# A routed layer on one core: rows that carry their token number, scattered back to token order

### Which function is being tuned?

```python
x = layernorm(x + attention(x))            # 16 heads of 16, softmax over heads
score = softmax(einsum('btd,ed->bte', x, Wg))
val, idx = top_k(score, 2); val = val / (val.sum(-1) + 1e-9)
comb = (one_hot(idx, 8) * val[..., None]).sum(-2)
out = 0
for e in range(8):
    a, b = split(einsum('btd,hd->bth', x, W1[e]) + b1[e])
    g = a * sigmoid(b)                      # 512 wide
    out = out + (einsum('bth,dh->btd', g, Wo) + bo) * comb[..., e:e+1]
x = layernorm(x + out)
```

### What was edited?

- The rows are kept in the core's memory (`x1`, all 32 tiles) and the store and reload by `x1_dram` is gone. Each row has two more numbers, its destination row in `routed_g` (token number, plus 4096 for the second choice) and its weight; it is sent to `routed_x` once with those of its first choice, and a slot later, after a small GpSimd copy, with those of its second.
- The statistics of the first layer norm move from VectorE to ScalarE (two passes with accumulation, and two one-column operations). The load of the transposed input is issued a slot earlier.
- In the expert stage VectorE multiplies by the weight with the gate, and GpSimd scatters the products to `routed_g` in token order; SyncE stored them in block order before. VectorE also adds the output bias to `x1` there, and `wo` is split into bf16 halves.
- The last stage loads a tile's two products with one plain DMA, adds them on GpSimd, and multiplies in bf16 halves (three products). The final scale and shift move from VectorE to ScalarE.

```diff
 # SyncE, stage one
-                t, jt, live, past = tile_of(m, j, -2, steady)
+                t, jt, live, past = tile_of(m, j, -3, steady)
                     sp.dma_start(xt[:, jt % GT], d["xT"][t]).then_inc(xt_in[jt % GT], 16)
-                    sp.wait_ge(x1_ready, t + 1)
-                    sp.dma_start(x1_dram[t], x1[:, jt]).then_inc(x1_stored, 16)
-                    sp.wait_ge(x1_stored, 16 * (t + 1))
 # ScalarE, stage one (VectorE: bn_stats, bn_aggr and the addition of eps are gone)
+                    act.activation(junk[:], res[:, b], ACT.Copy, accum_out=xsum[:]).then_inc(ln_step, 1)
+                    act.activation(neg_mean[:, b:b + 1], xsum[:], ACT.Copy, scale=-1.0 / D).then_inc(ln_step, 1)
+                    act.activation(junk[:], res[:, b], ACT.Square, bias=neg_mean[:, b:b + 1], accum_out=sqsum[:]).then_inc(ln_step, 1)
+                    act.activation(veps[:, b:b + 1], sqsum[:], ACT.Identity, bias=eps[:], scale=1.0 / D).then_inc(ln_step, 1)
 # GpSimd, stage one
-                        for s in range(TOPK):
-                            pool.indirect_dma_start(routed_x, bass.IndirectOffsetOnAxis(ap=posi[:, k, n, s:s + 1], axis=0),
-                                                    x1[:, k * GT + n], None).then_inc(scattered[n], 16)
+            def send(t, s):
+                q, n = divmod(t, GT)
+                pool.indirect_dma_start(routed_x, bass.IndirectOffsetOnAxis(ap=posi[:, q % 2, n, s:s + 1], axis=0),
+                                        x1[:, t], None).then_inc(sent[s][n], 16)
+            def send_second(t):
+                pool.wait_ge(sent[0][t % GT], 16 * (t // GT + 1))
+                pool.tensor_copy(x1[:, t, D:XW], second[:, t]).then_inc(id_set, 1)
+                send(t, 1)
...
 # stage two: VectorE, then GpSimd
-                    dve.tensor_tensor(grow[:, jb], lin[:], sig[:, jb], ALU.mult).then_inc(g_ready, 1)
+                    dve.scalar_tensor_tensor(out=grow[:, b % 4], in0=lin[:], scalar=xrow[:, b % 6, D + 1:XW], in1=sig[:, jb],
+                                             op0=ALU.mult, op1=ALU.mult).then_inc(g_ready, 1)
+                    if b % 2 == 1 and b // 2 < T:
+                        dve.scalar_tensor_tensor(out=x1[:, t, 0:D], in0=bo[:], scalar=csum[:, t:t + 1],
+                                                 in1=x1[:, t, 0:D], op0=ALU.mult, op1=ALU.add).then_inc(biased, 1)
-                    pool.tensor_tensor(xsplit[:, jb, 1], xrow[:, jb], xsplit[:, jb, 0], ALU.subtract).then_inc(x_lo_done, 1)
+                    pool.tensor_tensor(xsplit[:, jb, 1], xrow[:, b % 6, 0:D], xsplit[:, jb, 0], ALU.subtract).then_inc(x_lo_done, 1)
+                    pool.tensor_copy(row_id[:, b % 6:b % 6 + 1], xrow[:, b % 6, D:D + 1]).then_inc(row_id_set, 1)
+                b, jb, live, past = block_of(m, j, 4, steady)
+                    pool.wait_ge(g_ready, b + 1)
+                    pool.indirect_dma_start(
+                        routed_g, bass.IndirectOffsetOnAxis(ap=row_id[:, b % 6:b % 6 + 1], axis=0),
+                        grow[:, b % 4], None).then_inc(g_out[b % 4], 16)
...
 # stage three: SyncE, GpSimd, TensorE, ScalarE
+                    sp.dma_start(yg[:, jt], routed_g[0:N * TOPK].rearrange("(s t p) n -> t p s n", s=TOPK, p=P)[t]).then_inc(gathered[jt], 16)
-                        pool.indirect_dma_start(
-                            yg[:, jt, s], None, routed_g,
-                            bass.IndirectOffsetOnAxis(ap=pick[:, k, n, s:s + 1], axis=0)).then_inc(gathered[jt], 16)
+                    pool.tensor_tensor(mixed_g[:, jt % 2], yg[:, jt, 0], yg[:, jt, 1], ALU.add).then_inc(mixed, 1)
+                    for gg, w in ((gt_hi, wo_hi), (gt_lo, wo_hi), (gt_hi, wo_lo)):
+                        for c in range(CH):
+                            mm = pe.matmul(wo_bank[jt % 2][:, 0:D], gg[:, jt % 2, c * P:(c + 1) * P], w[:, c],
+                                           start=(n == 0), stop=(n == 3 * CH - 1))
+                    act.copy(gt_hi[:, jt % 2], gt_bank[jt % 2][:]).then_inc(gt_hi_done, 1)
+                        act.activation(o3[:, k, n], res3[:, k, n], ACT.Identity, bias=shift3[:, k, n:n + 1],
+                                       scale=rstd3[:, k, n:n + 1]).then_inc(out_ready, 1)
 # stage three: VectorE
-                    dve.scalar_tensor_tensor(out=mixed_g[:, jt % 2], in0=yg[:, jt, 1], scalar=comb[:, bass.ds(t, 1), 1],
-                                             in1=yg[:, jt, 0], op0=ALU.mult, op1=ALU.add).then_inc(mixed, 1)
+                    dve.tensor_tensor(gt_lo[:, jt % 2], gt_bank[jt % 2][:], gt_hi[:, jt % 2], ALU.subtract).then_inc(gt_lo_done, 1)
```

More of the change, by code:

```diff
@@ L29 @@
 NC = D // P
+XW = D + 2
 H, DH = 16, 16
@@ L44 @@
 ROWS = ZROW + (NB - USED) * BR
+PADS = E + NB - USED
+G_ROWS = N * TOPK + PADS * BR
 LN_EPS, GATE_EPS = 1e-5, 1e-9
@@ L102, in postln_kernel @@
         w1_lo = sb("w1_lo", [P, E, NC * 2 * HID], BF16)
[L103 to L107, removed]
+        x1 = sb("x1", [P, T, XW])
+        ids = sb("ids", [P, TOPK * T + PADS + 1])
+        second = sb("second", [P, T, 2])
         csum = sb("csum", [P, T])
@@ L133, in postln_kernel @@
         res = sb1("res", [P, 2, D])
-        stats = sb1("stats", [P, 6])
-        mv = sb1("mv", [P, 2, 2])
+        junk = sb1("junk", [P, D])
+        xsum = sb1("xsum", [P, 1])
+        sqsum = sb1("sqsum", [P, 1])
+        eps = sb1("eps", [P, 1])
         veps = sb1("veps", [P, 2])
-        neg_mean = sb1("neg_mean", [P, 1])
+        neg_mean = sb1("neg_mean", [P, 2])
         mean_shift = sb1("mean_shift", [P, U])
@@ L270, in postln_kernel @@
         w2_in = sem("w2_in")
-        table_step, zeros_set, tails_zeroed = sem("table_step"), sem("zeros_set"), sem("tails_zeroed")
+        table_step, pad_set, tails_padded = sem("table_step"), sem("pad_set"), sem("tails_padded")
         b1_in = sem("b1_in")
-        xrow_in = [sem(f"xrow_in{k}") for k in range(3)]
+        xrow_in = [sem(f"xrow_in{k}") for k in range(6)]
+        wo_in, wo_hi_done, wo_lo_done = sem("wo_in"), sem("wo_hi_done"), sem("wo_lo_done")
         x_hi_done, x_lo_done = sem("x_hi_done"), sem("x_lo_done")
@@ L293, in postln_kernel @@
         CONST_LOADS = 8
[L294 to L295 removed]
+        LATE_LOADS = 2
+        TAB = 17
         hidden_bank = [(ps_q, ps_kv), (ps_s, ps_t), (ps_y, ps_p)]
@@ L336, in group_of, with g_out_done @@
             return q, ((j - 10) // GT) % 2, j % GT == 2 and (steady or 0 <= q < NG), (lambda k: steady or q >= k)
[L338 to L343, removed]
+        def g_out_done(eng, b):
+            eng.wait_ge(g_out[b % 4], 16 * (b // 4 + 1))
         def block_slots(eng, slot):
@@ L362, in late_group, with pad_tails @@
             return g, ((j - lag) // GT) % 2, (j - lag) % GT == GT - 1 and (steady or 0 <= g < NG), (lambda k: steady or g >= k)
-        def zero_tails(eng, first):
+        def pad_tails(eng, first):
             eng.wait_ge(table_step, 1)
@@ L368, in zero_tails @@
                 end = eng.value_load(tab_end[0:1, e:e + 1], min_val=e * CAP, max_val=e * CAP + N)
-                eng.dma_start(routed_x[bass.ds(end, BR)], zeros[:]).then_inc(tails_zeroed, 16)
+                eng.dma_start(routed_x[bass.ds(end, BR)], pad[:, e:e + XW]).then_inc(tails_padded, 16)
         @block.sync
@@ L407, in slot @@
                 if not steady and m == 0 and j == GT:
-                    for name, buf in (("wo", wo), ("bo", bo), ("iota_p", iota_p)):
+                    for name, buf in (("bo", bo), ("iota_p", iota_p)):
                         sp.dma_start(buf[:], d[name]).then_inc(w2_in, 16)
-                    sp.wait_ge(zeros_set, 1)
+                    sp.wait_ge(pad_set, 2)
                     for k in range(NB - USED):
-                        sp.dma_start(routed_x[ZROW + k * BR:ZROW + (k + 1) * BR], zeros[:]).then_inc(tails_zeroed, 16)
+                        sp.dma_start(routed_x[ZROW + k * BR:ZROW + (k + 1) * BR], pad[:, E + k:E + k + XW]).then_inc(tails_padded, 16)
             slots(sp, slot)
[L416 to L419, removed]
+            pad_tails(sp, 0)
+            sp.wait_ge(tails_padded, 16 * (E + NB - USED))
+            for s in range(TOPK):
+                for n in range(GT):
+                    sp.wait_ge(sent[s][n], 16 * NG)
             sp.wait_ge(table_step, TAB)
@@ L424, in block_slot @@
                 if live:
-                    if past(3):
-                        sp.wait_ge(x_lo_done, b - 2)
+                    if past(6):
+                        g_out_done(sp, b - 6)
                     src = sp.value_load(tab_row[0:1, bass.ds(b, 1)], min_val=0, max_val=ROWS - BR)
[L428 to L432, removed]
+                    sp.dma_start(xrow[:, b % 6], routed_x[bass.ds(src, BR)]).then_inc(xrow_in[b % 6], 16)
             block_slots(sp, block_slot)
+            for b in range(NB - 4, NB):
+                g_out_done(sp, b)
             def late_slot(m, j, steady):
@@ L615, in slot @@
```

(117 more changed lines are left out.)

193 lines of the change are left out of this document (72 added, 121 removed).

### What did one profiled run look like?

How to read it: one execution, slowest core, us unless ns; L and a number is a source line. 1 busy time by engine, 2 the same in 40 slices (tenths; PEclk the granted TensorE clock), 3 DMA queues, 4 the chain that set the end, 5 groups by cost and what they waited for, 6 DMA issues and landing times.

```text
span 787.0 us, 11984 instructions
## 1 busy us (share of the span) xinstructions
PE 651.6 (83%) x3252; PEld 457.2 (58%) x3252; DVE 626.9 (80%) x1129; ACT 256.7 (33%) x585; POOL 472.0 (60%) x322
## 2 busy tenths in 40 slices
PE   4999989899899798998862149999999999477874
PEld 3787777767677576776741125555545554365753
DVE  1499999999999999999999527777777777376875
ACT  3013132232312222222211225555555554243341
POOL 4887769979799797998941622222222221677771
PEclk9899999999999999999995569999999999699998
DMA  8010121311312222112115524344334433678783
GB/s 263 23 67 28 34 81 47 116 53 54 107 48 76 78 68 101 53 55 101 47 41 183 198 72 141 136 141 142 138 131 141 141 138 119 205 222 272 236 252 108
DMA packets 58332, 91.71 MB, mean 117 GB/s; under 512 B 7997, under 2 KB 40509, under 8 KB 57246
## 3 DMA queue, kind: packets, MB, share of 16 engines
q1 hardware_dynamic: 43774, 56.34, 21.4%
q0 software_dynamic: 8256, 25.31, 10.2%
q10 hardware_dynamic: 6240, 9.32, 3.4%
HBM read 53.58 MB, written 37.36 MB: 116 GB/s over the span
## 4 chain that ended last, share of the span: by engine, by line
PE 29%; issue 28%; DVE 27%; POOL 12%; DMA 2%; ACT 1%; DVEq 0%; POOLq 0%; SPq 0%; ACTq 0%
DVE ps_o L995 16%; POOL sprod L821 7%; PE ps_kv L575 4%; PE ps_t L575 4%; PE ps_q L575 4%; PE ps_s L575 4%; PE ps_p L575 4%; PE ps_y L575 4%; PE ps_o L561 2%; PE ps_s L480 2%; DVE zsum L933 1%; POOL sprod L755 1%; DVE res L886 1%; POOL routed_x L784 1%; DVE stats L903 1%
## 5 line engine op out<-in xcount | busy, mean ns | idle before, releaser
L755 POOL TENSOR_TENSOR sprod<-qt,kv 128x4096 f32<-128x4096 f32 x32 | 229.1, 7161 | 57.2 <-ACT qt L649 43.3
L480 PE MATMUL ps_s<-sprod,eye 128*128 128x256 f32 x1024 | 230.8, 384 | 17.6 <-DVE sdiff L974 13.4
L480 PEld LDWEIGHTS ps_s<-sprod,eye 128*128 128x128 f32 x1024 | 193.7, 192 | 52.3 <-issue 22.7
L799 POOL TENSOR_TENSOR w_raw<-xrow,w_raw 128x256 bf16<-128x256 f32 x71 | 47.6, 670 | 159.2 <-ACT w_raw L701 159.2
L995 DVE TENSOR_REDUCE ps_o<-vprod 128x256 f32<-128x4096 f32 x32 | 141.3, 4416 | 0.0
L941 DVE TENSOR_TENSOR vprod<-ps_p,kv 128x4096 f32<-128x4096 f32 x32 | 141.2, 4414 | 0.0
L821 POOL DMA_INDIRECT sprod<-routed_g,pick x64 | 64.7, 1011 | 23.6 <-issue 16.7
L784 POOL DMA_INDIRECT routed_x<-x,posi x64 | 64.3, 1005 | 18.7 <-issue 15.2
L628 ACT COPY ot<-ps_t 128x256 f32<-128x256 f32 x32 | 11.9, 372 | 179.7 <-PE ps_t L499 113.7
L1110 DVE SCALAR_TENSOR_TENSOR w_raw<-sprod,comb 128x512 f32<-128x512 f32 x32 | 24.0, 751 | 32.0 <-ACT sprod L715 32.0
L499 PE MATMUL ps_t<-xt,wdown 128*128 128x128 f32 x128 | 23.9, 312 | 28.2 <-DMA xt<-in_xT_dram 19.6
(11 more groups left out here) (178 smaller groups left out, 1155.7 us busy)
## 6 DMA issues: line engine op xcount, KB each, us to landing
routed_g<-vprod SPq DMA_DIRECT2D x71, 256.0 KB, 2.0
xrow<-routed_x SPq DMA_DIRECT2D x71, 128.0 KB, 2.0
w_raw<-in_w_dram SPq DMA_DIRECT2D x8, 1024.0 KB, 4.8
xtok<-in_x_dram SPq DMA_DIRECT2D x32, 128.0 KB, 2.1
x_dram<-x SPq DMA_DIRECT2D x32, 128.0 KB, 1.7
sprod<-in_b_dram ACTq DMA_DIRECT2D x8, 512.0 KB, 7.7
x<-x_dram SPq DMA_DIRECT2D x32, 128.0 KB, 3.4
out_dram<-vprod ACTq DMA_DIRECT2D x8, 512.0 KB, 4.7
```

Of the source, the lines that this page charges most:

```text
L480: mm = pe.matmul(ps_s[:, 0:HG], eye[:], sprod[:, b, k], start=(k == 0), stop=(k == DH - 1))
L755: pool.tensor_tensor(sprod[:, b].rearrange("p d (h g) -> p d h g", h=H), qr, kr, ALU.mult).then_inc(sprod_ready, 1)
L799: pool.tensor_tensor(xsplit[:, jb, 1], xrow[:, jb], xsplit[:, jb, 0], ALU.subtract).then_inc(x_lo_done, 1)
```

### How fast was the old version?

| what | before |
|---|---|
| median of three runs | 789.91 us |
| the profiled execution: its own time | 789.36 us |
| the profiled execution: its span | 787.0 us |
| busy: TensorE, VectorE, GpSimd, ScalarE | 651.6, 626.9, 472.0, 256.7 us |
| moved by DMA | 91.71 MB, 117 GB/s on average |
| mean granted TensorE clock | 0.937 of full speed |
| the last row of `routed_x` lands | 455.9 us |
| first matmul of the experts starts | 463.6 us |

### What was predicted before the run?

VectorE and TensorE were taken to bound attention, TensorE the expert blocks, and the DMA engines the last stage once plain loads replace gathers. 790 - 16 + 2 - 26 = 750, rounded to 751 us; 8 in 10 between 735 and 769.

### Faster or slower?

Run time went down by 4.0%.

The kernel takes 759.25 us after the change (median of four runs, 755.35 to 759.44) against 789.66 us before (the median with a fourth run; 789.91 us was that of the first three): the ratio is 0.9597, with a 95% interval from 0.9561 to 0.9633. It is faster by some 30 us. The profiled execution after took 759.44 us by its own time, and its span is 757.6 us (789.36 and 787.0 us before).

The account below looks back on a forecast made before the run.

Parts of the forecast that it names:

- the terms of the sum: Whole kernel: 790 - 16 (attention) + 2 (expert blocks) - 26 (last stage) = 750, rounded to 751 us.
- The last stage, predicted -26 us: Last stage: GpSimd's two gathers of 1.01 us a tile go; 3.4 us a tile falls to 2.6, 26 us less.
- The new pace: Last stage: DMA engines limit at some 300 GB/s; 0.66 MB a tile is 2.2 us at best, 2.6 us taken.
- Attention, predicted -16 us: Attention with routing: statistics leaving VectorE, worth about 0.76 us a tile, count as 0.5 us of 32 tiles, 16 us.
- The mechanism: Attention: VectorE loses the statistics, about 0.76 us a tile; TensorE and GpSimd close behind limit the gain to 0.5 us.
- The second reason given: Attention: TensorE's wait for the transposed input, 18.9 us over 22 tiles, should shrink as SyncE no longer blocks on the store.
- The seam, predicted as even: Seam: a longer pipeline and second round of sends give back 2 us; a dropped wait for the store returns as much.
- The expert stage, predicted +2 us: Expert blocks: stay with TensorE; GpSimd's added work fits a block, but its in-order wait for the gated product costs 2 us.
- The rival that would have made the kernel slower: Expert blocks: GpSimd's in-order wait delays the low half, 0.7 us in 71 blocks; near 800 us, chance of slower 0.04.

### Why was the prediction right, and where its terms were off?

**The main cause.** The prediction was 751 us, faster, and 735 to 769 us as the range; measured are 759.25 us. The kernel became faster chiefly because the last stage no longer issues 64 gathers on GpSimd. Before the change they followed one another there, 3.01 us a tile, and the chain of waits of that stage ran through GpSimd alone. With the gathers alone put back in place of the plain loads (both kernels with the sum on VectorE) the last stage took 114.5 us against 89.0 us: 25.5 us of the 30.3 us that the stage gained. The sum's place adds 1.6 us (plain loads, sum on VectorE in place of GpSimd). The other 3.2 us were not taken apart; the weighting and the reload of rows that are gone are among the candidates. The attention stage's gain of 13.5 us was lost again in the two stretches behind it. Against the terms of the sum, attention came out worse by 2.5 us, the seam by 4.2 and the expert stage by 8.3, and the last stage better by 4.3; so part of the nearness of 751 to 759 us is luck, since errors of opposite sign met.

**The last stage, predicted -26 us, measured -30.3 us.** That GpSimd's gathers held the stage was right. The pace on either side was not. The stretch from 665 to 775 us was divided by 32 tiles and gave 3.4 us a tile, but it holds the head and the tail of the stage too: from first to last gather are 3.01 us a tile. The new pace was taken as 2.6 us with the DMA engines as its limit, from 300 GB/s at full share, worked out from gathers and the reload. Plain loads moved 388 GB/s in one slice of 18.9 us, where the DMA share stands at 1.05, so the engines were full; at that rate 0.66 MB would take 1.7 us (an estimate). In the steady part the DMA share is 0.82, and SyncE waited before 24 of the 32 loads for a buffer to come free. TensorE sets the pace instead, with 2.08 us a tile, of which 0.22 us is a stop for VectorE: with fp32 matmuls put back it is busy all 50 of 50 us, and a tile takes 2.17 us. Two errors of the same sign partly cancelled in the difference.

**Attention, predicted -16 us, measured -13.5 us up to the last positions.** The mechanism held: four tiles went from 50.25 to 48.4 us, 0.46 us a tile where 0.5 us was counted. With the statistics back on VectorE alone four tiles took 50.5 us and the kernel 776.96 us, so none of this gain comes without the time taken off VectorE. That this alone would have been enough, with the store of the rows kept, was not tested. The second reason given, TensorE's wait for the transposed input, is gone from the trace (18.9 us in 22 tiles before, none after), but it is worth nothing by itself: in the run with the statistics put back, whose attention gained nothing, it is gone as well.

**The seam, predicted as even, measured +4.2 us up to the first matmul.** The step was that a second round of sends costs 2 us and the dropped wait for the store gives as much back. A second send takes 2.0 us in place of 1.27, for GpSimd copies the second number and weight and waits before it. The last four tiles and the leftovers of the group before stand in a row there after the positions are known. And the dropped wait gave nothing back there: before the change the chain of waits from the last positions to the first matmul held no wait for the store.

**The expert stage, predicted +2 us, measured +10.3 us.** This is the term that was mis-sized most. The prediction looked at GpSimd's wait in order for the gated product, and at busy times, which all stayed below TensorE's. It missed a ring: a buffer for the rows of a block is loaded again only when the scatter of six blocks earlier has landed, while before the change it was free as soon as the rows were split. SyncE waited for such a landing before 60 of 71 loads, and 9 loads came late for ScalarE, by 5.0 us in all (before: one, by 0.6 us); at one such place TensorE stood still for two gaps of some 0.6 us. With the buffers given back as soon as the product is formed the stage took 211.3 us in place of 216.0, and no load came late. With VectorE's bias operation, which moved into this stage, left out as well it took 208.0 us. So the ring is worth 4.7 us and the operation 3.3 us; 2.3 us stay open. The rival that would have made the kernel slower, 0.7 us in each of 71 blocks by GpSimd's wait, did not come about: GpSimd waited for a gated product only three times, 5.3 us in all and behind its last subtraction, and before 70 of the 71 subtractions it stood waiting for ScalarE's half, so the order held nothing back. That rival's price was also not worked out well: it set 40 us of gain against 50 us of loss, though its own condition, plain loads that gain little, leaves only about 16 us.

### What carries over to other kernels?

Follow the chain of waits inside a stage before sharing out its time: where one engine's issue of indirect transfers fills the chain, moving the disorder to an earlier stage that has that engine idle can pay, as it did here, even if its busy time grows. When a scatter replaces a plain store, look at every buffer whose return waits for its landing: load, work, scatter and landing in a ring of six blocks can stop the engine that has the least slack, though no engine's busy share says so. Look there for loads that come late, not for the queue's waits alone. When one limit is lifted, work out the next one from each engine's time a tile, and take a DMA rate from transfers of the same kind.

### What did the runs show of the hardware?

A tiny VectorE operation can stand for as long as GpSimd works. The shift of the last layer norm handles 128x4 elements, with both of its inputs in SBUF. In the groups by line from 690 to 740 us it takes 1028 ns on average as changed, while GpSimd adds the two products, and 145 ns in the kernel with the sum on VectorE, where GpSimd is idle then (one fence for each kernel, as changed first).

```profile
L871 POOL TENSOR_TENSOR w_raw<-sprod 128x512 f32<-128x512 f32 x26 | 33.1, 1274 | 13.7 <-PE ps_q L584 8.9 <-PE ps_kv L584 4.8
...
L1156 DVE SCALAR_TENSOR_TENSOR shift<-mv,rstd 128x4 f32<-128x4 f32 x6 | 6.2, 1028 | 0.0
```

```profile
L1126 DVE TENSOR_TENSOR w_raw<-sprod 128x512 f32<-128x512 f32 x24 | 16.3, 680 | 0.0
...
L1156 DVE SCALAR_TENSOR_TENSOR shift<-mv,rstd 128x4 f32<-128x4 f32 x6 | 0.9, 145 | 0.0
```

VectorE's shift is the operation that stands in TensorE's chain once in four tiles, where TensorE stops for 0.87 us; that the stop comes from the shift's delay is read from the chain, and no run moved the shift alone. The Trainium skill, page SBUF — State Buffer, section SBUF: two separate sides, says that a VectorE operation with two SBUF inputs and a GpSimd operation that reads SBUF take turns on a shared pair of ports, and that the one that starts second waits for the whole of the first. The trace agrees: the shift that starts at 706.56 us ends at 707.59 us, just behind GpSimd's addition, which ends at 707.57 us. In the expert stage the bias operation takes 0.61 us on average beside GpSimd's work (0.48 us before the change, when it stood in the last stage), and, with the buffers given back early, GpSimd's copy of a row number falls from 271 to 195 ns on average when the bias operation is left out.
